# A decoder layer on one core: each tile's sums two slots behind its weights instead of one

## Chip, core and metric

One core of one Trainium2 chip runs the whole layer as one program. The metric is the device time of that program in microseconds, the median of several runs. The kernel before was measured in three runs.

## What is computed

The input is 128 sequences of 64 positions with 128 features (8192 rows), and a context of the same shape. Three blocks follow one another, with the rows of one feeding the next:

```python
x = layernorm(x + retention(x))        # 16 heads of 8, scores * decay mask, no softmax,
                                       # result normalised, times sigmoid gate, times Wo
x = layernorm(x + cross_attention(x, ctx))   # softmax over 64 keys
x = layernorm(x + ffn(x))
# ffn: causal self attention (softmax), h = layernorm(x + o)*g1 + b1,
#      top 2 of 8 experts (128 -> 512 -> 128, gelu), layernorm(h + moe)*g2 + b2
```

## The kernel before, in words

Rows are handled in 64 tiles of 128 rows (two sequences each), four tiles to a group (`GT = 4`), so 16 groups for each of the three attentions: 48 groups, 192 tiles. The list `STREAM` puts the 48 groups in one row: 16 of retention ("ret", groups 0 to 15), 7 of cross attention (16 to 22), then self and cross by turns from group 23 on (self at the odd groups 23 to 39, cross at the even ones to 40), and self alone from 41 to 47.

The order of the work is written out by hand. Time is cut into slots; slot `s` belongs to group `g = s // 4` and has a place `k = s % 4` in it. In each slot the functions `sp_slot`, `pe_slot`, `act_slot`, `pool_slot` and `dve_slot` append the instructions of that slot to each engine's queue. Engines run their own queues in order, and semaphores (`f_...`) make them wait for each other. Below, "weights(k)" means the weights step that stands in the slot with that `k`, and so on.

What an engine does in the slots that matter here:

- TensorE (`pe_slot`): for softmax groups the scores for the row maxima five slots behind (`pe_scores`, L453 and L468), a piece of the group's projections (`pe_first`: at k = 0 the turned rows L520, at k = 1 retention's gate L540, at k = 2 the keys L550, at k = 3 the queries L553), then the turned scores of the tile ten slots behind (`pe_weights`, LT = 10, L490), which wait until the tile before has been read from PSUM (`f_P(n - 1)`), then the sums over the keys of the tile eleven slots behind (`pe_sums`, L513 to L515, with one matmul L446 ahead in retention that only keeps the clock up), and a second piece (`pe_second`: k = 0 the turned maxima L596, k = 1 the turned result L520, k = 2 the output product L615, k = 3 the values L626). In some self groups (`g in CHOSEN`, ten of them from 29 to 47) the router of the experts stands at k = 1 (L575 to L583), and the keys at k = 2 wait for its logits to be copied (`f_lgs`, L906).
- The weights of a tile, `P32`, are written by VectorE in retention (`dve_decayed`, L836) and by ScalarE in softmax groups (`act_weights`, L723). GpSimd then makes the low part `Plo` (`pool_low`, L764), which the sums wait for (`f_Pl(n)`). `P32` and `Plo` have two buffers each, so tile n waits for the sums of tile n - 2.
- After each second tile a result `O` is copied out of PSUM (`results`): by ScalarE in retention (L859), by VectorE in softmax groups (L849 reciprocal, L861 product). The next pair's first sums wait for it (`f_O`).
- VectorE (`dve_slot`), besides: at k = 0 the low parts of the values (`dve_values`: in retention L826 adds the bias, ScalarE casts `Vh` L697, then L830), the maxima (L812), the low parts of keys (k = 2) and queries (k = 3) (L818), the residual (k = 3, L881), moments (`dve_scalars`, L868 and L872) of retention's result `O` at k = 2 and of the rows `xs` at k = 1 or k = 3, the affine step (L886, L888) of a finished self group at k = 1, and the choice of experts (L921 to L938) at k = 2 and, for the second expert, k = 0 of the next group.
- ScalarE: casts and copies of projections (kh L668, qh L675, gate L664, OT L712, mT L704), eight masked copies `Kz` of the keys (L684) in softmax groups, four at k = 2 and four at k = 3, and the normalisations (L729) at k = 0.
- GpSimd (`pool_slot`): at k = 1 the bias on `xs` (L789), at k = 2 the gate product (L792), at k = 3 the inverse deviations of retention's result (`pool_rescale(0, ...)`, L770 to L775), at k = 0 or 1 those of `xs`, and the scatter of routed rows (L782).

After slot 202 the expert phase starts: 135 blocks of 128 rows; the remaining slots of the attention (`behind`) are spread between its first blocks, one in each three.

The lines of the change in the kernel before:

```python
LS, LT = 5, 10
P32 = [sb(f"P32_{p}", [P, H * S]) for p in range(2)]
if 0 <= s - LT - 1 < TILES:
    pe_sums(s - LT - 1)
if k == 3 and begun(g - 3) and kind(g - 3) == "ret":      # pool_slot, after pool_low
    pool_rescale(0, g - 3)
if k == 2 and begun(g - 3) and kind(g - 3) == "ret":      # dve_slot
    dve.wait_ge(*f_O(2 * (g - 3) + 1))
    dve_scalars(0, g - 3, O[(g - 3) % 2])
```

Of the kernel before, what the change touches and what calls it, by code (L numbers as in the profile page):

```python
# [104 lines left out]
def build(nc, x, xt, ctxt, wmats, cols, rows, const_ident, const_masks, const_ids, const_tri, const_rev, const_steps, const_blocks, const_region, const_pads, const_rows, wg, w1, bb1t, w2, bb2, out):  # L105
# [88 lines left out]
    mT = [sb(f"mT{p}", [32, GW], F16) for p in range(2)]  # L194
    P32 = [sb(f"P32_{p}", [P, H * S]) for p in range(2)]
    Plo = [sb(f"Plo{p}", [P, H * S], F16) for p in range(2)]
    rden = [sb(f"rden{p}", [P, 2, 2, 8]) for p in range(2)]
# [125 lines left out]

    LS, LT = 5, 10
    GROUPS = 3 * NG
# [34 lines left out]
    def upper(n):  # L360
        return P32[n % 2][:, :].bitcast(BF16)[:, 1::2]

# [133 lines left out]
    def pe_sums(n):  # L496
        g, t = n // GT, n % GT
        nv = 2 * DH if kind(g) == "ret" else 2 * DH + 1
        if t == 0:
            pe.wait_ge(*f_Vl(g))  # L500
        if t % 2 == 0:
            pe.wait_ge(*f_O(n // 2 - 1))
        if kind(g) == "ret":
            pe_keep_clock(bank[:, PV_BANK, (t % 2) * 256:(t % 2) * 256 + 256], 1)
        pe.wait_ge(*f_Pl(n))
        up, lo = upper(n), Plo[n % 2]
        for c in range(8):
            cs = slice(c * P, (c + 1) * P)
            for b in range(2):
                rows_b = slice(64 * b, 64 * b + 64)  # L510
                at = (t % 2) * 256 + c * 32
                o = bank[:, PV_BANK + b, at:at + nv]
                pe.matmul(o, up[rows_b, cs], Vh[g % 3][rows_b, t, c, 0:nv], start=True, stop=False)  # L513
                pe.matmul(o, lo[rows_b, cs], Vh[g % 3][rows_b, t, c, 0:nv], start=False, stop=False)  # L514
                i = pe.matmul(o[:, 0:2 * DH], up[rows_b, cs], Vl[g % 3][rows_b, t, c, :], start=False, stop=True)  # L515
        i.then_inc(f_PV.of(n), 1)
# [113 lines left out]
    def pe_slot(s):  # L630
        g, k = s // GT, s % GT
        if NG * GT <= s - LS < TILES:
            pe_scores(s - LS)
        if begun(g):
            pe_first(g, k)
        router = k == 1 and g in CHOSEN
        if router and CHOSEN[g] < NG and s - LT - 1 < TILES:
            pe_turn_rows(CHOSEN[g])
        if 0 <= s - LT < TILES:
            pe_weights(s - LT)  # L640
        if 0 <= s - LT - 1 < TILES:
# [78 lines left out]
    def act_weights(n):  # L720
        act.wait_ge(*f_T(n))
        act.wait_ge(*f_PV(n - 2))
        act.activation(P32[n % 2][:, :], bank[:, T_BANK:T_BANK + 2, :].rearrange("p r n -> p (r n)"), ACT.Exp,  # L723
                       scale=SCALE).then_inc(f_P.of(n), 1)
# [7 lines left out]
    def act_slot(s):  # L732
# [11 lines left out]
        if NG * GT <= s - LT < TILES:  # L744
            act_weights(s - LT)
        if 0 <= s - LT - 1 < NG * GT and (s - LT - 1) % 2:
            results(act, s - LT - 1)
        if k == 2 and begun(g) and kind(g) != "ret":
# [12 lines left out]
    def pool_low(n):  # L761
        pool.wait_ge(*f_P(n))
        pool.wait_ge(*f_PV(n - 2))
        pool.tensor_tensor(Plo[n % 2][:, :], P32[n % 2][:, :], upper(n), ALU.subtract).then_inc(f_Pl.of(n), 1)  # L764

# [19 lines left out]
    def pool_slot(s):  # L785
# [7 lines left out]
        if k == 0 and last(g - 5):  # L793
            pool_rescale(1, g - 5)
        if 0 <= s - LT < TILES:
            pool_low(s - LT)
        if k == 3 and begun(g - 3) and kind(g - 3) == "ret":
            pool_rescale(0, g - 3)
        if k == 1 and begun(g - 5) and not last(g - 5):
# [33 lines left out]
    def dve_decayed(n):  # L833
        dve.wait_ge(*f_T(n))
        dve.wait_ge(*f_PV(n - 2))
        dve.tensor_tensor(P32[n % 2][:, :].rearrange("p (h k) -> p h k", k=S),  # L836
                          bank[:, T_BANK:T_BANK + 2, :].rearrange("p r (h k) -> p (r h) k", k=S),
# [103 lines left out]
    def dve_slot(s):  # L941
# [11 lines left out]
        if k == 2 and begun(g):  # L953
            dve_low(g, f_kh, l_K(g - 2), kl, kh, {"ret": "a_bk", "cross": "x_bk", "self": "k_zero"}[kind(g)], f_kl)
        if NG * GT <= s - LT - 1 < TILES and (s - LT - 1) % 2:
            results(dve, s - LT - 1)
        if k == 2 and begun(g - 3) and kind(g - 3) == "ret":
            dve.wait_ge(*f_O(2 * (g - 3) + 1))
            dve_scalars(0, g - 3, O[(g - 3) % 2])

# [3 lines left out]
        if k == 3 and last(g - 4):  # L964
            dve.wait_ge(*f_r(g - 4))
            dve_scalars(1, g - 4, tiles_of(g - 4))
        if s == GT * AT["self", 0]:
            dve_routing_constants()
        if k == 1 and last(g - 5) and s - LT - 1 < TILES:
            dve_affine(g - 5)  # L970
        if k == 1 and g in CHOSEN:
            dve_router(CHOSEN[g])
        if k == 1 and last(g - 5) and s - LT - 1 >= TILES:
            dve_affine(g - 5)
# [101 lines left out]

    BEHIND = TILES + LT + 1
    TABLE_SLOT = TILES + LS + 2
# [371 lines left out]
```

## Time and profile before

| what | value |
|---|---|
| time, median of 3 runs | 1309.25 us (1302.45 to 1314.21) |
| the profiled execution's own time | 1301.31 us |
| its span | 1300.0 us |
| mean granted TensorE clock | 0.869 |
| TensorE matmul / weight load busy | 1057.5 us (81%) / 744.4 us (57%) |
| VectorE, ScalarE, GpSimd busy | 912.2 us (70%), 817.3 us (63%), 922.2 us (71%) |

Times are from the span's start. Retention fills the stretch to about 260 us, cross attention alone to about 450 us, self and cross to about 870 us, the experts to about 1205 us, and the last layernorm the rest. A busy share over the whole span mixes these stages; what a change in one is worth is read from that stage. In a timeline row the bracket tells how long the engine stood idle before it and what ended that; an engine whose rows carry no bracket ran without a break.

### The profile page before, as it was taken

To read this page: it belongs to the slowest core of one execution; us is meant where nothing else is said; L and a number is where in the kernel's file an instruction comes from. 1 tells how busy PE (TensorE), PEld (TensorE's weight loads), DVE (VectorE), ACT (ScalarE), POOL (GpSimd) and SP (SyncE) were. 2 spreads that over 40 slices of the span, in tenths; PEclk is the share of its full clock that TensorE was granted. 3 is DMA by queue.
4 is the path that set the end of the run, shared out by engine and by line. 5 is a ranking of instruction groups with operands and counts; after the bars stand their busy time and mean duration, and the time that the engine had idled before them with its cause. 6 is when DMAs were issued, how large, how long until landed. Compare 5 with 4: busy or idle time off the path is not lost.

```text
span 1300.0 us, 45853 instructions
## 1 busy us (share of the span) xinstructions
PE 1057.5 (81%) x17645; PEld 744.4 (57%) x17645; DVE 912.2 (70%) x2367; ACT 817.3 (63%) x1864; POOL 922.2 (71%) x881
## 2 busy tenths in 40 slices
PE   5888888898989988888888898768898799998340
PEld 2555555554555555555555555557788698997000
DVE  4665565666777788888898888875555466664885
ACT  2345555578898887777777876425555366665355
POOL 3678777776666666777777765886777476675798
PEclk9988888887898999998888997859999799999555
DMA  5455322222222222322222222111222133332453
GB/s 159 111 162 137 112 77 70 64 59 60 68 75 78 77 69 74 83 73 71 82 77 58 64 67 68 54 41 54 65 71 77 56 102 95 96 93 70 128 146 97
DMA packets 132181, 108.61 MB, mean 84 GB/s; under 512 B 19563, under 2 KB 122476, under 8 KB 131932
## 3 DMA queue, kind: packets, MB, share of 16 engines
q1 hardware_dynamic: 123548, 88.29, 24.9%
q0 software_dynamic: 8416, 17.38, 4.1%
q8 instruction: 141, 2.31, 0.8%
q14 instruction: 76, 0.62, 0.2%
HBM read 41.58 MB, written 26.75 MB: 53 GB/s over the span
## 4 chain that ended last, share of the span: by engine, by line
POOL 30%; PE 28%; issue 17%; ACT 11%; DVE 7%; DMA 5%; POOLq 1%; SPq 1%; DVEq 1%; ACTq 0%
POOL Plo L764 13%; PE bank L1188 6%; PE bank L1197 6%; ACT Kz L684 5%; DMA xrow<-block_rows 4%; POOL rstd L773 4%; POOL block_rows L782 2%; ACT P L723 2%; PE bank L550 2%; POOL mrs L1360 2%; PE bank L615 2%; PE bank L553 2%; POOL xs L789 1%; PE bank L446 1%; DVE mx L812 1%
## 5 line engine op out<-in xcount | busy, mean ns | idle before, releaser
L764 POOL TENSOR_TENSOR Plo<-P 128x1024 f16<-128x1024 f32 x192 | 363.8, 1895 | 207.3 <-ACT P L723 135.5
L1240 POOL DMA_INDIRECT expert_rows<-yo,ix x135 | 169.2, 1254 | 93.2 <-DVE ix L1234 58.1
L1211 ACT ACTIVATE G<-bank,we 128x128 f32<-128x128 f32 x540 | 154.2, 368 | 83.9 <-PE bank L1188 83.0
L513 PE MATMUL bank<-Vh,P 64*128 64x17 f16 (+1 forms) x3072 | 141.4, 170 | 52.2 <-POOL Plo L764 50.1
L513 PEld LDWEIGHTS bank<-Vh,P 64*128 64x128 bf16 x3072 | 123.2, 94 | 95.6 <-issue 46.2
L684 ACT ACTIVATE Kz<-kh,col 128x512 f16<-128x512 f16 x256 | 163.3, 716 | 0.1
L782 POOL DMA_INDIRECT block_rows<-xs,slots x128 | 136.8, 1069 | 34.9 <-issue 32.5
L812 DVE TENSOR_REDUCE mx<-bank 128x16 f16<-128x1024 f32 x128 | 156.5, 1223 | 6.9 <-PE bank L468 5.8
L1188 PE MATMUL bank<-hTb,we 128*128 128x128 f32 x1080 | 148.7, 282 | 6.6 <-issue 4.3
L1197 PE MATMUL bank<-we,G 128*128 128x128 f32 x1080 | 148.5, 282 | 1.7 <-ACT G L1211 1.4
L1222 DVE COPY we<-wx 128x1156 f32 x135 | 104.5, 774 | 58.4 <-issue 51.8
L723 ACT ACTIVATE P<-bank 128x1024 f32<-128x1024 f32 x128 | 131.1, 1024 | 19.1 <-PE bank L490 17.8
L1188 PEld LDWEIGHTS bank<-hTb,we 128*128 128x128 f32 x1080 | 136.7, 198 | 7.6 <-issue 5.3
L514 PE MATMUL bank<-Vh,Plo 64*128 64x17 f16 (+1 forms) x3072 | 139.3, 168 | 0.1
L515 PE MATMUL bank<-Vl,P 64*128 64x16 f16 x3072 | 139.2, 167 | 0.2 <-issue 0.2
L1197 PEld LDWEIGHTS bank<-we,G 128*128 128x128 f32 x1080 | 136.2, 198 | 2.4 <-ACT G L1211 1.8
L514 PEld LDWEIGHTS bank<-Vh,Plo 64*128 64x128 f16 x3072 | 124.9, 94 | 0.5 <-issue 0.5
L515 PEld LDWEIGHTS bank<-Vl,P 64*128 64x128 bf16 x3072 | 124.4, 94 | 0.7 <-issue 0.5
L490 PEld LDWEIGHTS bank<-Qz,Kst 64*64 64x64 f16 x3072 | 61.8, 116 | 104.7 <-issue 77.0
L836 DVE TENSOR_TENSOR P<-bank,masks_f 128x1024 f32<-128x1024 f32 x64 | 78.1, 1220 | 60.8 <-PE bank L490 60.8
L446 PE MATMUL bank<-W,ident 128*128 128x256 f32 (+1 forms) x192 | 92.4, 567 | 17.8 <-DVE Vl L830 16.9
L490 PE MATMUL bank<-Qz,Kst 64*64 64x128 f16 x3072 | 86.7, 237 | 9.9 <-DVE P L836 9.0
(187 smaller groups left out, 2194.2 us busy)
## 6 DMA issues: line engine op xcount, KB each, us to landing
Qz<-qh SPq DMA_DIRECT2D x192, 64.0 KB, 2.0
Kst<-kh SPq DMA_DIRECT2D x192, 64.0 KB
xrow<-block_rows SPq DMA_DIRECT2D x135, 65.0 KB
y_t<-expert_rows SPq DMA_DIRECT2D x16, 512.0 KB, 4.2
Qz<-ql SPq DMA_DIRECT2D x96, 64.0 KB, 2.0
Kst<-kl SPq DMA_DIRECT2D x96, 64.0 KB
xT<-xt SPq DMA_DIRECT2D x16, 256.0 KB, 2.7
xs<-x SPq DMA_DIRECT2D x16, 256.0 KB, 3.5
```

The source lines that it names most:

```text
L513: pe.matmul(o, up[rows_b, cs], Vh[g % 3][rows_b, t, c, 0:nv], start=True, stop=False)
L514: pe.matmul(o, lo[rows_b, cs], Vh[g % 3][rows_b, t, c, 0:nv], start=False, stop=False)
L515: i = pe.matmul(o[:, 0:2 * DH], up[rows_b, cs], Vl[g % 3][rows_b, t, c, :], start=False, stop=True)
L684: i = act.activation(Kz[g % 2][:, slot, :], kh[g % 2][:, :], ACT.Identity, scale=column(f"slot{slot}"))
L723: act.activation(P32[n % 2][:, :], bank[:, T_BANK:T_BANK + 2, :].rearrange("p r n -> p (r n)"), ACT.Exp, scale=SCALE).then_inc(f_P.of(n), 1)
L764: pool.tensor_tensor(Plo[n % 2][:, :], P32[n % 2][:, :], upper(n), ALU.subtract).then_inc(f_Pl.of(n), 1)
L782: pool.indirect_dma_start(buf[:, :], bass.IndirectOffsetOnAxis(slots[i % 2][:, u:u + 1], 0), xs[:, i * GT + t, :], None).then_inc(l_rows.o ...
L812: dve.tensor_reduce(columns, bank[:, S_BANK:S_BANK + 2, :].rearrange("p r (j i k) -> p r j i k", i=2, k=S), AX_X, ALU.max, negate=True).th ...
L1188: i = pe.matmul(bank[:, 2 + p, c * P:(c + 1) * P], we[b][:, W1 + c * P:W1 + (c + 1) * P], hTb[p][:, :], start=True, stop=True)
L1197: i = pe.matmul(bank[:, 4 + p, 0:P], G[b][:, c, :], we[b][:, W2 + c * P:W2 + (c + 1) * P], start=c == 0, stop=c == FC - 1)
L1211: i = act.activation(G[b][:, c, :], bank[:, 2 + p, c * P:(c + 1) * P], ACT.Gelu_apprx_tanh, bias=we[b][:, B1 + c:B1 + c + 1])
L1240: pool.indirect_dma_start(ydst[:, :], bass.IndirectOffsetOnAxis(ix2[s % 4][:, :], 0), yo[s % 4][:, :], None).then_inc(b_sc.of(s), 16)
```

## The change

A tile's sums move one slot back (`LP = 12`, two slots behind its weights), and with them the copies of the result, which now stand at k = 1 and k = 3 instead of k = 0 and k = 2. `P32` and `Plo` get a third buffer, and tile n waits for the sums of tile n - 3. VectorE's moments of retention's result go from k = 2 to the end of k = 3, and GpSimd's deviations of it from the end of k = 3 to the start of k = 0 of the next group. The expert phase starts one slot later in the list.

```diff
-    LS, LT = 5, 10
+    LS, LT, LP = 5, 10, 12
-    P32 = [sb(f"P32_{p}", [P, H * S]) for p in range(2)]
-    Plo = [sb(f"Plo{p}", [P, H * S], F16) for p in range(2)]
+    P32 = [sb(f"P32_{p}", [P, H * S]) for p in range(3)]
+    Plo = [sb(f"Plo{p}", [P, H * S], F16) for p in range(3)]
@@ pe_slot (its router conditions alike)
-        if 0 <= s - LT - 1 < TILES:
-            pe_sums(s - LT - 1)
+        if 0 <= s - LP < TILES:
+            pe_sums(s - LP)
@@ act_weights, dve_decayed, pool_low
-        act.wait_ge(*f_PV(n - 2))
+        act.wait_ge(*f_PV(n - 3))
@@ act_slot, dve_slot
-        if 0 <= s - LT - 1 < NG * GT and (s - LT - 1) % 2:
-            results(act, s - LT - 1)
+        if 0 <= s - LP < NG * GT and (s - LP) % 2:
+            results(act, s - LP)
@@ pool_slot
+        if k == 0 and begun(g - 4) and kind(g - 4) == "ret":
+            pool_rescale(0, g - 4)
         if 0 <= s - LT < TILES:
             pool_low(s - LT)
-        if k == 3 and begun(g - 3) and kind(g - 3) == "ret":
-            pool_rescale(0, g - 3)
@@ dve_slot
-        if k == 2 and begun(g - 3) and kind(g - 3) == "ret":
-            dve.wait_ge(*f_O(2 * (g - 3) + 1))
-            dve_scalars(0, g - 3, O[(g - 3) % 2])
...
+        if k == 3 and begun(g - 3) and kind(g - 3) == "ret":
+            dve.wait_ge(*f_O(2 * (g - 3) + 1))
+            dve_scalars(0, g - 3, O[(g - 3) % 2])
-    BEHIND = TILES + LT + 1
+    BEHIND = TILES + LP
```

VectorE's queue in retention, from the weights at k = 2 of a group to the low parts of the values at k = 0 of the next one, before:

```order
L836 TENSOR_TENSOR P_0<-bank,masks_f 128x1024
L818 SCALAR_TENSOR_TENSOR kl<-bank,col,kh 128x512
L868 BN_STATS st<-O 128x6 x4
L872 BN_AGGR mv<-st 128x2 x4
L881 TENSOR_TENSOR xs<-bank,xs 128x4x128
L836 TENSOR_TENSOR P_1<-bank,masks_f 128x1024
L818 SCALAR_TENSOR_TENSOR ql<-bank,col,qh 128x512
L826 TENSOR_TENSOR V<-bank,row 128x512
L830 TENSOR_TENSOR Vl<-V,Vh 128x512
```

The same piece of VectorE's queue in the changed kernel:

```order
L836 TENSOR_TENSOR P_1<-bank,masks_f 128x1024
L818 SCALAR_TENSOR_TENSOR kl<-bank,col,kh 128x512
L881 TENSOR_TENSOR xs<-bank,xs 128x4x128
L836 TENSOR_TENSOR P_2<-bank,masks_f 128x1024
L818 SCALAR_TENSOR_TENSOR ql<-bank,col,qh 128x512
L868 BN_STATS st<-O 128x6 x4
L872 BN_AGGR mv<-st 128x2 x4
L826 TENSOR_TENSOR V<-bank,row 128x512
L830 TENSOR_TENSOR Vl<-V,Vh 128x512
```

The moments of O (L868, L872) moved from between the keys and the residual to right ahead of the values (L826).

VectorE's queue in a cross group behind a routed self group (groups 30, 32 and so on), from the maxima at k = 0 to the affine step at k = 1, before (L849 and L861 are the copy of the result, L921 to L938 the choice of the second expert, L886 and L888 the affine step):

```order
L812 TENSOR_REDUCE mx<-bank 128x8x2
L849 RECIPROCAL rden<-bank 128x32
L861 TENSOR_TENSOR O<-bank,rden 64x16x8 x4
L921 TENSOR_REDUCE m<-lg 128x4
L923 TENSOR_TENSOR eq<-lg,m 128x32
L926 TENSOR_TENSOR pr<-eq,rev 128x32
L928 TENSOR_REDUCE r<-pr 128x4
L930 TENSOR_TENSOR chosen<-rev,r 128x4x8
L938 TENSOR_REDUCE chosen<-chosen 128x8
L812 TENSOR_REDUCE mx<-bank 128x8x2
L886 TENSOR_TENSOR xs<-xs,row 128x4x128
L888 TENSOR_TENSOR xs<-xs,row 128x4x128
```

The same piece in the changed kernel:

```order
L812 TENSOR_REDUCE mx<-bank 128x8x2
L921 TENSOR_REDUCE m<-lg 128x4
L923 TENSOR_TENSOR eq<-lg,m 128x32
L926 TENSOR_TENSOR pr<-eq,rev 128x32
L928 TENSOR_REDUCE r<-pr 128x4
L930 TENSOR_TENSOR chosen<-rev,r 128x4x8
L938 TENSOR_REDUCE chosen<-chosen 128x8
L812 TENSOR_REDUCE mx<-bank 128x8x2
L849 RECIPROCAL rden<-bank 128x32
L861 TENSOR_TENSOR O<-bank,rden 64x16x8 x4
L886 TENSOR_TENSOR xs<-xs,row 128x4x128
L888 TENSOR_TENSOR xs<-xs,row 128x4x128
```

The copy of the result moved from ahead of the choice to behind the maxima of k = 1.

## Rows read from the trace of the kernel before

**Rows 1.** Waits over the span: engine, line, released by: us, times, longest.
```profile
PE bank L513 <- POOL Plo L764: 50.1, 52, 2.7
```

**Rows 2.** Timeline, one retention group: start, us, engine, line, operation, out<-in [idle before<-releaser].
```profile
152.21 1.22 DVE L836 TENSOR_TENSOR P<-bank,masks_f 128x1024 f32<-128x1024 f32 x1
160.24 1.27 POOL L792 TENSOR_TENSOR OT<-OT,gate 128x512 f32<-128x512 f32 x1
161.66 1.13 PE L615 MATMUL bank<-W,OT 128*128 128x128 f32 x8 [0.46 <-POOL OT L792]
165.26 1.16 PE L626 MATMUL bank<-W,xT 128*128 128x128 f32 x8
166.46 0.69 DVE L826 TENSOR_TENSOR V<-bank,row 128x512 f32<-128x512 f32 x1 [0.41 <-PE bank L626]
168.50 1.22 DVE L836 TENSOR_TENSOR P<-bank,masks_f 128x1024 f32<-128x1024 f32 x1
```

**Rows 3.** Timeline, retention, copies of a result and its moments.
```profile
143.62 1.07 ACT L859 COPY O<-bank 64x128 f32<-64x128 f32 x4 [1.79 <-PE bank L515]
144.72 0.87 DVE L868 BATCH_NORM_STATS2 st<-O 128x6 f32<-128x128 f32 x4 [1.18 <-ACT O L859]
145.92 0.66 DVE L881 TENSOR_TENSOR xs<-bank,xs 128x512 f32<-128x512 f32 x1
151.91 1.07 ACT L859 COPY O<-bank 64x128 f32<-64x128 f32 x4 [0.35 <-PE bank L515]
```

**Rows 4.** Two retention groups as windows: length, PE, PEld, DVE, ACT, POOL busy, PEclk, DMA, GB/s.
```profile
150.16:166.46 16.30, 14.14 (x298) 8.47 (x300) 10.39 (x26) 8.72 (x21) 13.06 (x15) 0.90 0.30 82
132.29:150.16 17.87, 15.49 (x298) 9.50 (x299) 10.49 (x25) 8.61 (x21) 13.77 (x15) 0.81 0.36 108
```

**Rows 5.** Timeline, group 34 (cross) behind the routed self group 33.
```profile
556.07 1.20 DVE L861 TENSOR_TENSOR O<-bank,rden 64x128 f32<-64x128 f32 x4
557.77 1.92 POOL L764 TENSOR_TENSOR Plo<-P 128x1024 f16<-128x1024 f32 x1
558.19 1.55 DVE L930 TENSOR_TENSOR chosen<-rev,r 128x32 bf16<-128x32 f32 x1
559.84 0.19 PE L513 MATMUL bank<-Vh,P 64*128 64x17 f16 x2 [2.61 <-POOL Plo L764]
561.78 0.69 ACT L712 ACTIVATE OT<-bank,col 128x512 f32<-128x512 f32 x1 [0.91 <-PE bank L520]
562.02 3.82 DVE L888 TENSOR_TENSOR xs<-xs,row 128x512 f32<-128x512 f32 x1
562.24 1.19 POOL L789 TENSOR_TENSOR xs<-xs,row 128x512 f32<-128x512 f32 x1
563.38 1.89 POOL L764 TENSOR_TENSOR Plo<-P 128x1024 f16<-128x1024 f32 x1
564.25 0.69 ACT L668 ACTIVATE kh<-bank,col 128x512 f16<-128x512 f32 x1 [1.78 <-PE bank L550]
566.89 0.73 DVE L818 SCALAR_TENSOR_TENSOR kl<-bank,col,kh 128x512 f16<-128x512 f32 x1
568.93 0.69 ACT L675 ACTIVATE qh<-bank,col 128x512 f16<-128x512 f32 x1 [0.64 <-PE bank L553]
573.48 0.69 DVE L830 TENSOR_TENSOR Vl<-bank,Vh 128x512 f16<-128x512 f32 x1 [1.84 <-ACT Vh L697]
```

**Rows 6.** The affine step's second half over the span: ns min/median/max, first and last start.
```profile
L888 DVE TENSOR_TENSOR xs<-xs,row x16: 692/694/3819, 457.4 to 926.5; 128x512 f32<-128x512 f32 x16
```

**Rows 7.** Timeline, group 35 (self, routed), k = 1 and the keys of k = 2.
```profile
577.68 0.20 PE L575 MATMUL bank<-regionb,onesb 1*128 1x64 bf16 x1
579.39 0.18 DVE L906 COPY lg<-bank 128x32 f32<-128x32 f32 x1
579.85 1.12 PE L550 MATMUL bank<-xT,W 128*128 128x512 f32 x2
```

**Rows 8.** Timeline, group 24, the sums at k = 1.
```profile
393.07 0.20 PE L513 MATMUL bank<-Vh,P 64*128 64x17 f16 x2 [0.43 <-POOL Plo L764]
```

More of the change, by code:

```diff
@@ L360, in upper @@
     def upper(n):
-        return P32[n % 2][:, :].bitcast(BF16)[:, 1::2]
+        return P32[n % 3][:, :].bitcast(BF16)[:, 1::2]
     def softmaxed(g):
@@ L505, in pe_sums @@
         pe.wait_ge(*f_Pl(n))
-        up, lo = upper(n), Plo[n % 2]
+        up, lo = upper(n), Plo[n % 3]
         for c in range(8):
@@ L636, in pe_slot @@
         router = k == 1 and g in CHOSEN
-        if router and CHOSEN[g] < NG and s - LT - 1 < TILES:
+        if router and CHOSEN[g] < NG and s - LP < TILES:
             pe_turn_rows(CHOSEN[g])
@@ L640, in pe_slot @@
             pe_weights(s - LT)
-        if 0 <= s - LT - 1 < TILES:
-            pe_sums(s - LT - 1)
-        if router and s - LT - 1 < TILES:
+        if 0 <= s - LP < TILES:
+            pe_sums(s - LP)
+        if router and s - LP < TILES:
             pe_router(CHOSEN[g])
         pe_second(g, k)
-        if router and s - LT - 1 >= TILES:
+        if router and s - LP >= TILES:
             if CHOSEN[g] < NG:
@@ L721, in act_weights @@
         act.wait_ge(*f_T(n))
-        act.wait_ge(*f_PV(n - 2))
-        act.activation(P32[n % 2][:, :], bank[:, T_BANK:T_BANK + 2, :].rearrange("p r n -> p (r n)"), ACT.Exp,
+        act.wait_ge(*f_PV(n - 3))
+        act.activation(P32[n % 3][:, :], bank[:, T_BANK:T_BANK + 2, :].rearrange("p r n -> p (r n)"), ACT.Exp,
                        scale=SCALE).then_inc(f_P.of(n), 1)
@@ L762, in pool_low @@
         pool.wait_ge(*f_P(n))
-        pool.wait_ge(*f_PV(n - 2))
-        pool.tensor_tensor(Plo[n % 2][:, :], P32[n % 2][:, :], upper(n), ALU.subtract).then_inc(f_Pl.of(n), 1)
+        pool.wait_ge(*f_PV(n - 3))
+        pool.tensor_tensor(Plo[n % 3][:, :], P32[n % 3][:, :], upper(n), ALU.subtract).then_inc(f_Pl.of(n), 1)
     def pool_rescale(j, g):
@@ L834, in dve_decayed @@
         dve.wait_ge(*f_T(n))
[L835 to L836 removed]
+        dve.wait_ge(*f_PV(n - 3))
+        dve.tensor_tensor(P32[n % 3][:, :].rearrange("p (h k) -> p h k", k=S),
                           bank[:, T_BANK:T_BANK + 2, :].rearrange("p r (h k) -> p (r h) k", k=S),
@@ L954, in dve_slot @@
             dve_low(g, f_kh, l_K(g - 2), kl, kh, {"ret": "a_bk", "cross": "x_bk", "self": "k_zero"}[kind(g)], f_kl)
-        if NG * GT <= s - LT - 1 < TILES and (s - LT - 1) % 2:
-            results(dve, s - LT - 1)
-        if k == 2 and begun(g - 3) and kind(g - 3) == "ret":
-            dve.wait_ge(*f_O(2 * (g - 3) + 1))
-            dve_scalars(0, g - 3, O[(g - 3) % 2])
+        if NG * GT <= s - LP < TILES and (s - LP) % 2:
+            results(dve, s - LP)
         if k == 1 and begun(g - 5) and not last(g - 5):
@@ L966, in dve_slot @@
             dve_scalars(1, g - 4, tiles_of(g - 4))
+        if k == 3 and begun(g - 3) and kind(g - 3) == "ret":
+            dve.wait_ge(*f_O(2 * (g - 3) + 1))
+            dve_scalars(0, g - 3, O[(g - 3) % 2])
         if s == GT * AT["self", 0]:
             dve_routing_constants()
-        if k == 1 and last(g - 5) and s - LT - 1 < TILES:
+        if k == 1 and last(g - 5) and s - LP < TILES:
             dve_affine(g - 5)
@@ L972, in dve_slot @@
             dve_router(CHOSEN[g])
-        if k == 1 and last(g - 5) and s - LT - 1 >= TILES:
+        if k == 1 and last(g - 5) and s - LP >= TILES:
             dve_affine(g - 5)
```

## The prediction

> **What bounds the kernel now.** I read the waits first. TensorE stands 50.1 us in front of the first sums matmul until GpSimd has the low parts [rows 1]. The change aims at this number, so it is the most that the later sums can save. Then I asked, from the timelines of single groups, whether that wait lies on the path of its stage.
>
> In retention it doesn't. The reader should follow one ring through [rows 2]. Weights P(0) end at 152.21 + 1.22 = 153.43. From there GpSimd works without a break (low parts, bias, low parts, deviations of xs, gate product) until 161.51. The output product starts at 161.66; behind it in TensorE's queue stand queries, weights(3), sums(3) and the values, which start at 165.26. VectorE adds the values' bias at 166.46, ScalarE casts, VectorE subtracts, and the next group's P(0) starts at 168.50: 16.29 us after the last one. No wait of the sums for `Plo` is in this ring; those at k = 0 and 1 lie beside GpSimd's work.
>
> In a cross group behind a routed self group [rows 5] the sums at k = 1 wait 2.61 us, yet VectorE runs without a break from 553.95 (values of group 33) to the query's low part at 571: keys' low part at 566.89, and the queries, which need its bank free, follow; ScalarE gets them at 568.93, then makes P(3), four Kz and the cast Vh, and VectorE's next values start at 573.48. So VectorE sets k = 0 to 2, and ScalarE k = 3. Two of VectorE's steps are held up: L930 takes 1.55 where a step of its size takes about 0.19 (L906's 0.18 [rows 7]) and ends when GpSimd's low parts end (557.77 + 1.92 = 559.69), and L888 takes 3.82 where 0.69 is the median [rows 6], and ends just behind GpSimd's second low parts (563.38 + 1.89 = 565.27).
>
> **Retention: slower.** Sums(3) now precede the copy of O, and the moments of O stand ahead of the values in VectorE's queue. So the values no longer start 1.20 us behind TensorE's value product (165.26 to 166.46), but behind sums, copy and moments. From the start of the copy to VectorE being free is 145.92 - 143.62 = 2.30 [rows 3]. The copy starts about 0.18 behind the end of the sums, where TensorE's next product starts too: at k = 0 the copy stands at 151.91 [rows 3], and TensorE's product had started at 151.73. That makes 2.48 against 1.20: +1.28 a group, in the ring. It happens where moments of O (groups 3 and up) meet values with a bias (up to group 15): 13 times, +16.6 us. GpSimd's deviations of O start as the values do and last 1.8, while P(0) ends 168.50 + 1.22 - 166.46 = 3.26 behind them: covered. Bounds: 0 if the ring has slack I don't see, 13 x 2.48 = 32 if all of it is added.
>
> The clock: groups of 16.30 at a granted clock of 0.90 take turns with groups of 17.87 at 0.81 [rows 4]; the difference, 1.57, is the output product and queries at the lower level of 1.2 GHz instead of 2.4. The sums at k = 1 no longer wait, so TensorE reaches the output product early and stands idle some 3 us until the gate product is done, right ahead of the ring's part on TensorE. If that pulls the clock down in the 6.5 short groups too, it costs 6.5 x 1.57 = 10; if it lifts it in the long ones, -10. I take +5, since the gap lies at the worse place.
>
> **Cross attention, groups 17 to 28: a little faster.** Here values, turned maxima, scores, weights(1), sums(1), turned result, keys form the path, and sums(1) wait 0.43 for `Plo` [rows 8]. Twelve groups: -5 us. Bounds 0 and, doubled, -10.
>
> **Cross groups behind routed ones: faster, but not by the sums' wait.** The copy of O (0.35 + 1.20) leaves k = 0, so the choice starts 1.55 earlier, at about 555.7, and is through before GpSimd's low parts start at 557.77: 1.55 - 0.19 = 1.36 saved. Maxima(1) then end by about 558.2, the copy (sums(1) are done at 558) by 559.9, and the affine step needs 1.4: it ends near 561.3, before GpSimd's bias starts at 562.24, so its 3.82 - 0.69 = 3.13 fall away as well. That puts the keys' low part up to 4.5 us earlier. What is late next is ScalarE: it stood idle 0.91 + 1.78 + 0.64 = 3.3 between the turned result and the queries [rows 5], and some 0.5 of that stays, for weights(2) need the maxima's DMA. I take 2.8. The same is held in the even groups 32 to 46 (in 38, 44 and 46 it is the first half, L886, that is held): eight groups, -22.4 us. Bounds: 0 if GpSimd and VectorE still collide, and -27 with ScalarE's whole idle time.
>
> The SBUF page of the Trainium skill ("SBUF — State Buffer", section "SBUF: two separate sides") says that a Vector instruction with two SBUF inputs and a GpSimd one can't both have the shared pair of ports, and that whichever starts first keeps it for its whole duration. The trace agrees with the first half and not with the second: L888 started 0.22 us ahead of GpSimd's bias, and it was L888 that was held for 3.82 us while the bias took its 1.19 [rows 5]. By the page a start before 562.24 would do; by the rows the step has to be finished by then, which leaves 0.9 us in place of 1.6.
>
> **Routed self groups: slower.** With the copy of O at k = 1, VectorE does maxima (0.61 earlier than before, from 576.2, as the scores are there), the copy (sums(1) end at 577.68, so until 579.3), moments 1.27 and only then the copy of the logits, which ends at about 580.85 instead of 579.57; TensorE's keys, at 579.85 until now, wait for it [rows 7]. ScalarE has no idle time from the keys to the cast of the values, so the whole +1.0 passes: ten groups, +10 us. Bounds 0 and 10 x 1.55 = 15.5.
>
> **Buffers, start and end.** The third buffer keeps the distance: tile n waits for sums that stand one slot later, but of one tile earlier. No gain, no loss. The last sums stand one slot later ahead of the experts: a copy of 1.55 at most, +1.5; the slots that ran between expert blocks run three blocks earlier, with the same instructions: 0.
>
> **Sum.** 16.6 + 5 - 5 - 22.4 + 10 + 1.5 = +5.7 us. Against the profiled execution, 1301.3 + 5.7 = 1307; against the median, 1309.25 + 5.7 = 1315. That execution was quicker than all three timed runs, so I take the middle, 1311. A measurement tells about 1% (13 us) from no change, and this isn't that much.
>
> **Rivals.**
>
> *Slower: VectorE is still held.* Place: the affine step in the even groups 32 to 46. If it starts a microsecond later than worked out (the normalised rows come late, or scores for maxima(1) do), L888 again meets bias and low parts and ends at 565.8 whatever came before. Then the 22.4 stay in: 5.7 + 22.4 = +28, 1337 on the median. For it: it decides on less than a microsecond, and GpSimd's own times shift too. Against: VectorE's queue is fixed, and nothing is added ahead of the affine step.
>
> *Faster: the sums' wait was on the path.* The 50.1 us go and the new order costs little: 1309 - 50 = 1259, or half of it, 1284. For it: it is the plain reading of [rows 1], and TensorE is the busiest engine. Against: GpSimd's ring in retention, VectorE's unbroken run in the cross groups.
>
> *Faster: the clock recovers.* With fewer short waits the clock stays at 2.4 GHz longer: retention -10 instead of +5, cross groups at -27: 16.6 - 10 - 5 - 27 + 10 + 1.5 = -14, 1295. Against: in retention, idle time is gathered, not removed.
>
> *The change doesn't reach the time.* Moments and copies find cover in both stages and VectorE's gain is taken by ScalarE: 1309.
>
> **How the numbers follow.** Forecast 0.38, VectorE still held 0.28, the wait was on the path 0.10, clock recovers 0.14, no effect 0.10. Around the forecast the bounds of the terms give 1296 to 1326. With cases of both signs close by, the range reaches from the faster rivals' middle to the slower one: 1286 to 1338. Faster by over 1%: 0.10 and most of 0.14, 0.23. Slower by over 1%: 0.28 and some of the forecast, 0.34. Within 1%: 0.43.
>
> **What would show it.** Right: TensorE's wait for `Plo` nearly gone; retention groups of 17.6 us and more, with a VectorE wait for ScalarE's copy of O ahead of the moments and an idle gap of some 3 us ahead of the output product; L888 at 0.69 in the even groups 32 to 44 and those groups near 17 us instead of 19.5; keys of routed groups waiting for the logits. Wrong: retention groups at 16.3 (the ring isn't the one told), L888 or L886 still at 3 us or more, or routed groups still at 16.1. The forecast falls if the two stages don't move against each other.

## The result and the profile after

The changed kernel takes 1334.6 us (median of 10 runs, 1323.7 to 1345.0), the kernel before beside it 1305.2 us (10 runs): ratio 1.021, interval 1.017 to 1.025. It is slower by 2.1%. The profiled execution took 1331.75 us (span 1330.4), at a mean granted clock of 0.855 where it was 0.869. The forecast was 1311 with a range of 1286 to 1338: the time lies in the range, but its size is that of the slower rival, and the forecast's own sum (+5.7 us) was too small by 25 us.

The wait that the change aims at is gone. Waits of the changed kernel (engine, line, released by: us, times, longest):

```profile
PEld bank L513 <- POOL Plo L764: 4.8, 16, 0.3
...
PE bank L446 <- DVE Vl L830: 33.6, 30, 2.7
DVE mx L812 <- PE bank L468: 31.0, 26, 2.3
PE bank L490 <- DVE P L836: 28.0, 16, 2.6
...
PE bank L550 <- DVE lg L906: 14.0, 10, 2.0
PE bank L453 <- DVE mx L812: 10.6, 7, 3.0
```

TensorE's matmuls no longer have a row for this wait, where [rows 1] has 50.1 us; only the weight loads ahead of them (PEld) still wait, 4.8 us in all. The other lines show what took its place. The same lines of the kernel before:

```profile
PEld bank L513 <- POOL Plo L764: 39.0, 56, 1.4
...
PE bank L446 <- DVE Vl L830: 16.9, 23, 0.9
PE bank L490 <- DVE P L836: 9.0, 15, 1.3
...
PE bank L453 <- DVE mx L812: 5.3, 8, 2.3
PE bank L550 <- DVE lg L906: 0.9, 1, 0.9
```

TensorE's waits for `Vl`, `P`, `mx` and `lg` went from 32.1 to 86.2 us: +54.1, against 50.1 saved. The list nearly balances, and the profiled execution is still 30 us longer (TensorE's busy time rose by 8.1, the rest of its span by 22.3), so the profile must be read by stage. The starts of `Vl` (one in each group) give the places. After minus before, in us, one profiled execution of each:

| stretch | forecast | measured |
|---|---|---|
| to the end of group 15 (retention) | +21.6 | +15.3 |
| group 16 | 0 | +0.9 |
| groups 17 to 28 (cross attention alone, then by turns) | -5 | -1.3 |
| group 30 | 0 | -0.3 |
| even groups 32 to 46 | -22.4 | -15.6 |
| routed groups 29 to 47 | +10 | +29.2 |
| behind group 47, with the experts | +1.5 | +2.3 |
| sum | +5.7 | +30.4 |

**Retention** in the changed kernel, timeline of VectorE (start, us, engine, line, operation, out<-in, [idle before<-releaser]) from one group's values to the next one's weights:

```profile
178.25 1.22 DVE L836 TENSOR_TENSOR P<-bank,masks_f 128x1024 f32<-128x1024 f32 x1
...
192.57 0.87 DVE L868 BATCH_NORM_STATS2 st<-O 128x6 f32<-128x128 f32 x4 [0.61 <-ACT O L859]
193.47 0.38 DVE L872 BATCH_NORM_AGGREGATE mv<-st 128x2 f32<-128x6 f32 x4
193.77 0.66 DVE L826 TENSOR_TENSOR V<-bank,row 128x512 f32<-128x512 f32 x1
195.17 0.69 DVE L830 TENSOR_TENSOR Vl<-V,Vh 128x512 f16<-128x512 f32 x1 [0.74 <-ACT Vh L697]
195.78 1.22 DVE L836 TENSOR_TENSOR P<-bank,masks_f 128x1024 f32<-128x1024 f32 x1
```

The values (L826) no longer wait for TensorE, as in [rows 2]; they stand behind moments that wait 0.61 for ScalarE's copy. TensorE's value product starts at 191.29, so V follows it by 2.48 (it was 1.20), which is the forecast's own number. P(0) to P(0) is 17.53. Windows of this group and the next (length, PE, PEld, DVE, ACT, POOL busy, PEclk, DMA, GB/s) answer to [rows 4]:

```profile
178.25:195.78 17.53, 14.16 (x290) 8.65 (x290) 10.49 (x27) 8.61 (x21) 13.25 (x15) 0.90 0.27 78
195.78:215.40 19.62, 16.41 (x290) 9.91 (x290) 10.55 (x27) 8.61 (x21) 13.30 (x15) 0.74 0.25 70
```

A group at the clock of 0.90 has become longer by the 1.25 of the ring, and the low-clock group has grown from 17.87 to 19.62, but from group 5 to 15 it is every third one, where it was every second. The gap ahead of the output product is there as well:

```profile
187.69 1.13 PE L615 MATMUL bank<-W,OT 128*128 128x128 f32 x8 [0.98 <-POOL OT L792]
```

**Self and cross by turns.** Group 33 (routed) and the start of 34 in the changed kernel, TensorE first, then VectorE:

```profile
557.54 1.90 PE L446 MATMUL bank<-W,ident 128*128 128x512 f32 x2 [1.08 <-DVE Vl L830]
559.91 0.64 PE L468 MATMUL bank<-Kz,qh 64*64 64x512 f16 x4
566.03 1.10 PE L550 MATMUL bank<-xT,W 128*128 128x512 f32 x2 [1.35 <-DVE lg L906]
```

```profile
556.80 0.69 DVE L830 TENSOR_TENSOR Vl<-bank,Vh 128x512 f16<-128x512 f32 x1 [1.43 <-ACT Vh L697]
560.68 1.23 DVE L812 TENSOR_REDUCE mx<-bank 128x16 f16<-128x1024 f32 x1 [2.05 <-PE bank L468]
562.63 0.36 DVE L849 RECIPROCAL rden<-bank 128x32 f32<-128x32 f32 x1 [0.72 <-PE bank L515]
563.02 1.20 DVE L861 TENSOR_TENSOR O<-bank,rden 64x128 f32<-64x128 f32 x4
565.71 0.18 DVE L906 COPY lg<-bank 128x32 f32<-128x32 f32 x1
568.02 0.75 DVE L818 SCALAR_TENSOR_TENSOR kl<-bank,col,kh 128x512 f16<-128x512 f32 x1 [0.55 <-ACT kh L668]
...
569.12 1.77 DVE L926 TENSOR_TENSOR pr<-eq,rev 128x32 f32<-128x32 f32 x1
...
576.92 0.69 DVE L830 TENSOR_TENSOR Vl<-bank,Vh 128x512 f16<-128x512 f32 x1
579.54 0.19 DVE L930 TENSOR_TENSOR chosen<-rev,r 128x32 bf16<-128x32 f32 x1
584.18 3.44 DVE L886 TENSOR_TENSOR xs<-xs,row 128x512 f32<-128x512 f32 x1
```

The same group before:

```profile
537.89 0.69 DVE L830 TENSOR_TENSOR Vl<-bank,Vh 128x512 f16<-128x512 f32 x1 [1.84 <-ACT Vh L697]
543.81 0.18 DVE L906 COPY lg<-bank 128x32 f32<-128x32 f32 x1
...
549.13 0.19 DVE L926 TENSOR_TENSOR pr<-eq,rev 128x32 f32<-128x32 f32 x1
553.95 0.69 DVE L830 TENSOR_TENSOR Vl<-bank,Vh 128x512 f16<-128x512 f32 x1 [0.25 <-ACT Vh L697]
...
538.63 1.13 PE L446 MATMUL bank<-W,ident 128*128 128x512 f32 x2
540.10 0.41 PE L468 MATMUL bank<-Kz,qh 64*64 64x512 f16 x4
544.25 1.13 PE L550 MATMUL bank<-xT,W 128*128 128x512 f32 x2
```

The group took 16.06 and takes 20.12. From `Vl` to the keys (L550) it was 6.36 and is 9.23 (+2.87); from the keys to the next `Vl` 9.70, now 10.89 (+1.19).

The first part has two roots. The copy of the logits L906 stands behind the copy of O and the moments, as forecast. But the maxima are not early, as the forecast had them: the head of the group runs at TensorE's lower level (L446 1.90 where it was 1.13, L468 0.64 where it was 0.41), so the scores end 3.75 behind `Vl`, where it was 2.62, and the sums that the copy needs come 0.72 after VectorE is free. What TensorE did ahead of L446: it stood idle 1.08, waiting for `Vl`.

The second part is the choice of the first expert, at k = 2. It took 0.19 in L926 and takes 1.77. The copy of O no longer stands ahead of it, so it meets GpSimd's low parts:

```profile
568.90 1.94 POOL L764 TENSOR_TENSOR Plo<-P 128x1024 f16<-128x1024 f32 x1 [1.37 <-ACT P L723]
```

From `kl` on VectorE has no gap, so the 1.58 (1.77 - 0.19) lie on the way to `Vl`, which now starts straight behind the moments, while ScalarE's `Vh` had been ready since 575.74; before, it was `Vh` that `Vl` waited for, by 0.25. All ten routed groups hold this choice for 1.65 to 1.77 us at L926 or L930; before, none did, and none does in the kernels whose softmax sums stand one slot behind (runs 2, 3 and 10). What left k = 0 of the even groups came back at k = 2 of the odd ones.

In group 34 the choice is no longer held, as forecast (L930 0.19, where [rows 5] had 1.55). It isn't through before GpSimd's low parts, though: L930 starts at 579.54, 0.03 ahead of them. The affine step still is held (L886, above):

```profile
584.02 1.19 POOL L789 TENSOR_TENSOR xs<-xs,row 128x512 f32<-128x512 f32 x1
585.16 1.90 POOL L764 TENSOR_TENSOR Plo<-P 128x1024 f16<-128x1024 f32 x1
```

L886 started 0.16 behind the bias and ended at 587.62. The SBUF page of the Trainium skill ("SBUF — State Buffer", section "SBUF: two separate sides") would have it held here, since GpSimd began first, and this row agrees, though the hold lasted over the low parts behind the bias as well; [rows 5] had the same hold with VectorE 0.22 ahead. The step starts 7.26 behind `Vl`, as before (7.28), where the forecast had 5.95: here too the head of the group ran at the lower level (L446 took 1.54), so the scores for maxima(1) came late. Over the even groups 32 to 46 the affine step was held in all eight before, by 22.5 us beyond its own 0.69, and is held in four now (34, 38, 44, 46), by 8.0. The difference, 14.5, is nearly the -15.6 of the table. The 1.36 a group that the choice no longer loses aren't seen on top: the next maxima wait for scores instead (at 580.87, idle 0.82 until L468).

### The profile page after: what moved, and what is told of

Read it like the earlier page. It is cut to its first block, busy times and chain, and to the rows that moved or that the text cites. A ratio compares the mean times of both kernels' runs of the same rounds, so it can differ in the third digit from the quotient of the medians.

```text
span 1330.4 us, 45854 instructions
## 1 busy us (share of the span) xinstructions
PE 1065.6 (80%) x17645; PEld 748.9 (56%) x17645; DVE 903.2 (68%) x2367; ACT 818.7 (62%) x1864; POOL 921.4 (69%) x881
## 4 chain that ended last, share of the span: by engine, by line
PE 33%; POOL 19%; issue 14%; ACT 13%; DVE 12%; DMA 5%; SPq 1%; DVEq 1%; POOLq 1%; ACTq 0%
ACT Kz L684 6%; PE bank L1188 5%; PE bank L1197 5%; POOL Plo L764 4%; DMA xrow<-block_rows 3%; PE bank L446 3%; PE bank L553 3%; PE bank L550 3%; POOL rstd L773 3%; PE bank L615 2%; DVE st L868 2%; POOL mrs L1360 2%; POOL block_rows L782 2%; ACT P L723 2%; DVE O L861 2%
## 5 line engine op out<-in xcount | busy, mean ns | idle before, releaser
L723 ACT ACTIVATE P<-bank 128x1024 f32<-128x1024 f32 x128 | 131.1, 1024 | 22.5 <-PE bank L490 22.5
L490 PEld LDWEIGHTS bank<-Qz,Kst 64*64 64x64 f16 x3072 | 65.0, 122 | 127.4 <-issue 82.8
L446 PE MATMUL bank<-W,ident 128*128 128x256 f32 (+1 forms) x192 | 97.3, 594 | 33.9 <-DVE Vl L830 33.6
L490 PE MATMUL bank<-Qz,Kst 64*64 64x128 f16 x3072 | 90.9, 245 | 30.0 <-DVE P L836 28.0
```

Source lines behind the costliest of these rows:

```text
L490: i = pe.matmul(bank[64 * b:64 * b + 64, T_BANK + r, j * P:(j + 1) * P], Kst[g % 2][64 * r:64 * r + 64, j, at:at + S], Qz[g % 2][64 * r:64 ...
L723: act.activation(P32[n % 3][:, :], bank[:, T_BANK:T_BANK + 2, :].rearrange("p r n -> p (r n)"), ACT.Exp, scale=SCALE).then_inc(f_P.of(n), 1)
```

## The experiments

All ratios are to the kernel before, with their 95% intervals; stretches are differences of the starts of `Vl`, from one profiled execution of each kernel.

**1, 2. Each half alone.** A tile's sums are put 11 or 12 slots behind its own slot, by its stage.

```diff
+    LAGS = (11, 12)      # ret_one_slot; (12, 11) in soft_one_slot
+    def summed(s):
+        return [n for n in (s - 12, s - 11) if 0 <= n < TILES and s - n == LAGS[n >= NG * GT]]
-        if 0 <= s - LP < TILES:
-            pe_sums(s - LP)
+        for n in summed(s):
+            pe_sums(n)
...
```

Copies follow the sums. In `ret_one_slot` moments and deviations of retention's result go back to k = 2 and k = 3 as well.

> The changed kernel with retention put back: the 64 retention tiles are summed one slot behind their weights, moments of O at k = 2 again; softmax tiles two slots behind. Theory (two losses that don't touch each other: the values behind the moments in retention, and the routed self groups' head): retention groups at 16.3 and 17.9 by turns, the softmax part as in the changed kernel, so 15 us of the 30 gone: about 1.1% slower than before, near 1320. Rival 1 (the softmax part carries the whole loss, since a wait given back in retention would be lost elsewhere): no change from the changed kernel, ratio 1.02. Rival 2 (the clock after retention is what hurts the routed groups): the whole 30 us go, ratio 1.00.

> The other half: retention as in the changed kernel (two slots), softmax tiles one slot behind as before. Theory: retention groups at 17.55 and 19.6, routed self groups back at 16.06 and the cross groups behind them at 19.5: 15 us over the kernel before, ratio 1.012. If the two halves are independent, the losses of this run and of the one with retention put back add up to those of the change (about 30 us). Rival: most of the loss sits in softmax, ratio 1.00 here.

Measured: 1.014 (1.009 to 1.019) with retention as before, 1.019 (1.014 to 1.023) with softmax as before. Each half loses by itself. In the traces the changed half costs 13.3 us in `soft_one_slot` (to the end of group 15) and 13.9 in `ret_one_slot` (groups 16 to 47); in the changed kernel the same stretches cost 15.3 and 12.8. So the loss has two places. But the part that was put back is slow as well: in `ret_one_slot` retention took 10.3 us longer than before and the experts 7.2, in `soft_one_slot` the softmax groups 9.7. That may be why the halves come to 3.2% and the whole to 2.1%. The 10.3 look like that execution's own, which was the slowest of the four: with the same retention, runs 3 and 8 end group 15 at +1.8 and -0.4.

In `soft_one_slot` the routed groups 31 to 39 are back at 16.06 to 16.16, and the affine step is held in all eight even groups, as before. The even groups take 20.1 to 21.5 where they took 19.1 to 22.0, at a mean granted clock of 0.78 instead of 0.85; whether the change in retention does this, or the execution, isn't shown. Sizes of single parts are therefore good to some ten us only.

**3. The third buffer alone.**

```diff
-    P32 = [sb(f"P32_{p}", [P, H * S]) for p in range(2)]
+    P32 = [sb(f"P32_{p}", [P, H * S]) for p in range(3)]
-        act.wait_ge(*f_PV(n - 2))
+        act.wait_ge(*f_PV(n - 3))
...
```

> The kernel before with three buffers for weights and low parts and nothing else. Theory: the wait for a free buffer never ends last, so 0 us, ratio 0.998 to 1.002. Rival (P or Plo wait for the sums of two tiles ago in the cross groups where the sums are late): 1 to 2 us less for each of eight cross groups, ratio 0.99.

Measured: 0.9995 (0.9976 to 1.0014). Buffers bring nothing and cost nothing.

**4, 5. Are the moments in retention's ring?** One run moves them behind the values' bias, between L826 and L830; one does the four statistics twice (the second time into a spare tile).

```diff
# moments_behind_values, in dve_values (the same three lines at k == 3 go)
+        if begun(g - 3) and kind(g - 3) == "ret":
+            dve.wait_ge(*f_O(2 * (g - 3) + 1))
+            dve_scalars(0, g - 3, O[(g - 3) % 2])
# moments_twice, at k == 3
+            for t in range(GT):
+                dve.bn_stats(junk[:, t, :], O[(g - 3) % 2][:, t, :])
```

> The changed kernel with VectorE's moments of O between the values' bias (L826) and their low parts (L830), where VectorE waits 0.74 us for ScalarE's cast anyway. Theory (the ring through the values carries retention's loss): the values start 1.2 us behind the product again, moments put 1.27 - 0.74 = 0.5 into the ring, so short retention groups of 16.8 instead of 17.55: 13 x 0.75 = 10 us less than the changed kernel, about 1324, ratio to before 1.014. Rival (the sums' place on TensorE makes the loss, not the moments): groups stay at 17.55 or above, ratio 1.02.

> The changed kernel with retention's first statistics (four BN_STATS, 0.86 us) done a second time ahead of the real ones, into a tile that nobody reads. Theory (moments of O stand in the ring that sets retention's groups): each short group grows by 0.87, from 17.55 to 18.4, 13 groups = 11 us over the changed kernel. Rival (the moments lie beside GpSimd's work, and something else makes 17.55): groups stay at 17.55.

Doubling 0.87 us of statistics made short groups 18.32 instead of 17.55 (+0.77), and the end of group 15 is 12.9 us later (11 expected); ratio 1.037 (1.027 to 1.047). So moments stand in the ring. Moving them behind the bias missed: 1.026 (1.021 to 1.031), with a shortest group of 17.20 and not 16.8, and most from group 8 on at 18.2 to 19.4. GpSimd shows why, in the timeline of that kernel:

```profile
101.43 0.51 POOL L770 TENSOR_SCALAR ve<-mv 128x4 f32<-128x4 f32 x1 [1.25 <-DVE mv L875]
...
103.32 0.20 POOL L775 TENSOR_TENSOR nmr<-mv,rstd 128x4 f32<-128x4 f32 x1
103.47 1.89 POOL L764 TENSOR_TENSOR Plo<-P 128x1024 f16<-128x1024 f32 x1
```

The deviations wait for the moments and end at 103.5, when P(0) has been ready for 0.5 us (VectorE finished it at 102.98). That is about the 0.4 between 16.8 and 17.20: what VectorE gives, GpSimd takes, and the ring goes over from one to the other. Retention as a whole ends as late as in the changed kernel (+14.9 us against +15.3), so what makes this kernel slower still isn't retention: 7.2 us of it lie behind group 47, and why wasn't found.

**6, 7. The two roots in the routed groups.** One run keeps the clock at the group's head with three more matmuls, which compute nothing that is used; one copies the logits ahead of the moments of `xs`.

```diff
# head_clock, pe_slot, k == 0
+            if 22 <= g and GT * g - LP < TILES:
+                pe_keep_clock(bank[:, PV_BANK, 256:512], 3)
# router_early, dve_slot, ahead of dve_scalars(1, ...)
+        early = k == 1 and g in CHOSEN and not last(g - 5)
+        if early:
+            dve_router(CHOSEN[g])
...
```

> The changed kernel with three 256-column matmuls (about 1.05 us) more on TensorE at k = 0 from group 22 on, in the gap of 1.1 us ahead of the wait for the values' low parts; their output is overwritten by later sums. Theory (a granted clock of half speed at the head of the group, L446 taking 1.5 to 1.9 us instead of 1.12, costs 1.4 us in each routed self group and pushes the affine step of the next group into GpSimd's bias): L446 at 1.12 in most groups, routed groups from 19.5 to 18.1, ten groups and some of the held affine steps = 14 us or more under the changed kernel. Rival (the clock falls later in the same group all the same, since the idle time is only spread differently): no change within 5 us, L446 at full speed but other products slow.

> The changed kernel with VectorE's router step (among it the copy of the logits, L906) ahead of the moments of xs in routed self groups. Theory (keys wait 1.35 us for the logits): the keys' wait falls to 0.1, nine or ten groups = 12 us under the changed kernel, ratio to before 1.012. Rival (VectorE's maxima of k = 2 are what ends last anyway): no change.

Measured: 1.015 (1.005 to 1.025) and 1.017 (1.008 to 1.027). Both intervals take in the 1.021 of the changed kernel, so that either is a gain is read from the traces alone: each removes its wait and gets half of its price. Waits for `Vl` and for the logits, first `head_clock`, then `router_early` (lines are shifted by 2 in the first):

```profile
PE bank L550 <- DVE lg L908: 13.7, 10, 1.7
PE bank L453 <- DVE mx L814: 7.8, 4, 3.7
PE bank L446 <- DVE Vl L832: 6.2, 4, 2.1
```

```profile
PE bank L446 <- DVE Vl L830: 33.3, 30, 2.7
PE bank L453 <- DVE mx L812: 20.3, 12, 3.0
PE bank L550 <- DVE lg L906: 2.3, 2, 2.0
```

`head_clock` has 27 us fewer in front of L446, a granted clock of 0.93 in the stretch 450 to 860 us (0.88 in the changed kernel), no held affine step in the even groups 32 to 46, and is 6.9 us ahead at group 47 (14 expected). `router_early` brings the routed groups from some 19.5 to 17.9, but six of the eight even ones return to 19.4 to 20.6: now their affine step meets GpSimd's bias and low parts again, in seven of eight by 1.2 to 2.9 us (L453 waits 20.3 instead of 10.6 for the maxima queued behind it). In both kernels the choice at k = 2 still has a step of 1.65 to 1.78. `router_early` is 5.8 us ahead at group 47 (12 expected).

**8. Retention as before, softmax as changed, with both mends.**

> Retention put back to one slot, and in softmax groups both the three matmuls at the head and the router ahead of the moments. Theory (the three losses are separate): from +18 us of the run with retention put back, 14 and 12 fall away: 8 us under the kernel before, ratio 0.994. Rival (the two remedies act on one and the same wait): 6 us over before, ratio 1.004 or more.

Measured: 0.9905 (0.9866 to 0.9944), 1293.6 us. This is faster than the kernel before. Between the starts of `Vl` in groups 15 and 47 it is 28.3 us quicker than run 1, which has the same sums, while each mend alone brought 6.9 and 5.8: together they bring more than their sum. That the later sums pay with both roots gone is not shown in full, since the two mends were not tried on the kernel before. What the trace shows is the gain in the even groups, which no kernel with one slot has. Routed groups are mostly at 18.0 (16.06 before), even ones at 16.0 to 16.2 where they took 19.1 to 22: neither half of the affine step is held in groups 32 to 46, nor the choice at k = 0. At group 47 it is 14.8 us ahead of before, of which the experts' part gives 8.6 back; why wasn't found.

**9, 10, 11. GpSimd's bias out of the ring.** In all three `k == 1` becomes `k == 3` ahead of the bias L789, so in retention it stands where GpSimd waits for P(3) anyway.

```diff
# pool_slot
-        if k == 1 and begun(g) and kind(g) != "self":
+        if k == 3 and begun(g) and kind(g) != "self":
             ...
             pool.tensor_tensor(tiles_of(g), tiles_of(g), brow(...), ALU.add)
```

> The changed kernel with GpSimd's bias on xs (L789, 1.18 us) at the head of k = 3 instead of k = 1; the work is the same. In retention GpSimd stands idle 1.99 us there (ahead of Plo at 191.38), and at k = 1 the bias lies between two low parts, in the chain from P(0) to the gate product. Theory (the ring of retention runs through GpSimd's queue): the gate product comes 1.15 us earlier, the output product's idle time of 0.98 goes, short groups take 16.6 instead of 17.55, 14 x 0.98 = -13.7 us, ratio to before 1.011. The affine step of the even groups 32 to 46 then meets only the low parts, which may give up to 1 us more in some. Rival (the ring runs through TensorE or ScalarE there, GpSimd's gap is beside it): short groups stay at 17.5, ratio 1.021.

> The kernel before with the same move of GpSimd's bias from k = 1 to the head of k = 3 (idle there: 2.11 us). Theory: TensorE waits only 0.46 us ahead of the output product (its own queue from the first sums on ends just before), so short groups go from 16.30 to 15.84 and the 14 groups save 6.5 us: ratio 0.995. If TensorE's sums, which wait for low parts, move up as well, as far as 15.15 and -16 us, 0.988. Rival (no GpSimd in the ring): 1.000.

> The faster version of the runs so far (retention one slot behind, softmax groups two slots, the keep-clock matmuls and the early copy of the logits; ratio 0.990) with the same move of the bias. Theory: retention is that of before, so it saves the same 6.5 us: ratio 0.985. Rival: 0.990 if GpSimd isn't in the ring, and above it if the bias at k = 3 delays low parts of the softmax groups, where GpSimd's idle time at that place is smaller.

| kernel | ratio | interval | same kernel with the bias at k = 1 |
|---|---|---|---|
| `bias_late` (the changed kernel) | 1.007 | 1.004 to 1.011 | 1.021 |
| `before_bias_late` | 0.988 | 0.981 to 0.996 | 1 |
| `ret_one_both_bias_late` | 0.981 | 0.973 to 0.988 | 0.9905 |

One moved instruction of 1.18 us brings 1.0 to 1.4% in each; in the last the two intervals just touch. GpSimd and TensorE in `bias_late`, one retention group:

```profile
190.66 3.79 POOL L764 TENSOR_TENSOR Plo<-P 128x1024 f16<-128x1024 f32 x2 [1.16 <-DVE P L836]
...
196.31 1.27 POOL L792 TENSOR_TENSOR OT<-OT,gate 128x512 f32<-128x512 f32 x1
...
199.65 1.19 POOL L789 TENSOR_TENSOR xs<-xs,row 128x512 f32<-128x512 f32 x1
```

```profile
193.96 1.92 PE L550 MATMUL bank<-xT,W 128*128 128x512 f32 x2
196.37 1.22 PE L446 MATMUL bank<-W,ident 128*128 128x256 f32 x2
198.23 1.16 PE L615 MATMUL bank<-W,OT 128*128 128x128 f32 x8
```

Two low parts run back to back, and the output product starts with no idle time ahead of it (0.98 in the changed kernel). TensorE's own queue is the end now, with keys (1.92) and L446 (1.22) at its lower level. Groups 7 to 14 all take 16.7 to 17.0; the turns of 17.5 and 19.6 are gone. The end of group 15 is 13.5 us earlier than in the changed kernel (13.7 expected, by groups of 16.6). In `before_bias_late` retention gives only 3.8 us of the 11 to 13 that are gained by the end (groups 5 to 15 take 16.64 on average instead of 17.16); most of the rest comes from group 29 on. So the ratio is the expectation's second number, 0.988, but not by its route, in which retention alone saved 16 us. In the even groups L888's longest time fell from 3.82 to 2.69 us and L886's from 4.15 to 3.03, some 1.13 less where the bias lasts 1.19:

```profile
L888 DVE TENSOR_TENSOR xs<-xs,row x16: 692/693/2686, 453.0 to 915.0; 128x512 f32<-128x512 f32 x16
```

This row answers to [rows 6]. The last kernel has the lowest median, 1286.2 us, but its interval overlaps that of `before_bias_late`, which has nothing but the moved bias: between the two nothing is decided.

In the last kernel the expected saving didn't come where it was expected. Its retention ends 2.1 us later than in run 8, with a steady 17.07 from group 6 on. GpSimd is out of the ring there, for no output product of these groups waits for it; but all of them run at TensorE's lower level (its lines are shifted by 6):

```profile
180.26 2.07 PE L621 MATMUL bank<-W,OT 128*128 128x128 f32 x8
```

In a short group of the kernel before it took 1.13 [rows 2]. The granted clock of groups 5 to 15 is 0.82 on average, 0.89 in run 8. What the bias gave to the ring, the lower level took back. The 7 us that this kernel's profiled execution is shorter than run 8's lie in later stretches, 4.5 of them in the experts' part.

**How far the stretches hold.** Kernels with the same queues in a stretch show the scatter of single executions, as differences from `before`:

| stretch | as in the kernel before | as in the changed kernel |
|---|---|---|
| to the end of group 15 | -0.4, +1.8, +10.3 (runs 8, 3, 1) | +15.3, and +13.3, +14.4, +15.5 (runs 2, 6, 7) |
| groups 17 to 28 | +3.8, +4.2 (runs 2, 3) | -1.3, and +1.5, +0.8, +1.2 (runs 1, 4, 5) |
| even groups 32 to 46 | +6.1, -2.1 (runs 2, 3) | -15.6, and -15.1, -20.5, -13.2 (runs 1, 4, 5) |
| routed groups 29 to 47 | -2.7, -1.3 (runs 2, 3) | +29.2, and +28.3, +33.3, +24.0 (runs 1, 4, 5) |

Behind group 47, where all kernels run the same experts, it is between 0.0 and +9.7. So the signs in retention, in the even and in the routed groups are safe, and the one in groups 17 to 28 isn't. What doesn't scatter at all is the place of the hold: with softmax sums two slots behind (nine kernels) the choice at k = 2 is held in all ten routed groups and the one at k = 0 in none of the even groups 32 to 46; with one slot (four kernels) it is none of ten and all of eight.

## Why the prediction was right and wrong

**What bounds the kernel: right.** The 50.1 us of [rows 1] went, and the time went up. The wait lay beside other work in retention and in the cross groups. Runs 4, 5 and 9 show retention's ring where the prediction drew it: through VectorE's moments and values, and through GpSimd.

**Retention, ring term: right.** 1.28 a group forecast, 17.54 - 16.29 = 1.25 measured, and run 5 shows the moments in it.

**Retention, clock term: too high.** +5 forecast. Groups 5 to 15 take 18.30 on average, before 17.16: 1.14 each, slightly below the ring term, so the clock cost nothing that shows over it; a microsecond either way is within the scatter. Low-clock groups are longer, but rarer. The granted clock of these groups did fall, from 0.86 to 0.80. The gap stands ahead of L615 as forecast, but at 0.98 in place of 3 us: TensorE's keys wait 0.52 for ScalarE's gate, run at the lower level (2.07) and fill the rest.

**Cross attention: not decided.** -1.3 of -5. The sums' wait of 0.43 [rows 8] is gone in these groups, but kernels with the same queues there lie up to 4 us apart, so neither the forecast nor 0 is ruled out.

**Even groups: right in kind, two thirds of the size.** -15.6 of -22.4. The second expert's choice at k = 0 is no longer held. The affine step still is in four of eight, since it starts when GpSimd's bias does. That is the slower rival's mechanism, and its condition too (in group 34 the scores for maxima(1) came late), decided on less than a microsecond, as it said; it came true by a third, not in full. In run 6, with the head of the group at the full level, no affine step is held in groups 32 to 46.

**Routed groups: the step that failed.** +10 forecast, +29.2 measured. The step read "VectorE does maxima (0.61 earlier than before, from 576.2, as the scores are there)", and stopped at the keys. Two things were missed. The maxima were not early: the head of the group ran at TensorE's lower level, and scores and sums(1) came late, so that L906's delay is 2.99 in group 33 (from 5.92 to 8.91 behind `Vl`) and not 1.28; that is the +2.87 of the keys. And the choice of the first expert at k = 2, which the step didn't look at, also loses the copy ahead of it and falls beside GpSimd's low parts: +1.19. The prediction saw just this for the choice at k = 0, and took the gain there without asking where the same code stands a second time. Runs 6 and 7 each remove one root and get half of its price. Run 8, with both and retention as before, turns the sign: 1.014 in run 1 becomes 0.9905, though the choice at k = 2 is still held in all ten groups. What that hold costs alone was not tried: the trace shows it on the path in group 33.

**Buffers and end: right.** 0.9995 in run 3, and +2.3 us behind group 47 for +1.5.

So the likeliest case was too quick because one term was put at a third of its size. The slower rival's time of 1337 is close to 1334.6, but its cause is not what made it: its 22.4 us account for 6.8, and the routed groups for 19.2, while retention was put 6.3 too high. That the measured time lies inside the range is luck in that sense: the range reached that far for another reason.

Left open: why the part behind group 47 takes up to 9.7 us longer in some executions (8.6 in run 8, 4.1 in run 11), what the hold at k = 2 costs alone, and what the two mends would bring without the later sums.

## What to carry to other kernels

A wait that is moved away from one engine is worth reading by stage: draw the ring of that stage, and look at what each moved instruction now stands ahead of, at each place where it stands, not only where the wait was. Where the engine of the ring has idle time at another place of the round, one instruction moved into it (here GpSimd's bias, from k = 1 to k = 3) can bring more than a deeper pipeline: alone it gave 0.988 where the deeper pipeline gave 1.021. Two mends that each return half may turn a loss into a gain together, so try the pair before the change is given up, and try it on the kernel before as well, or the gain can't be told from the change's own.

## What was not expected of the hardware

- GpSimd's short operations stretch beside VectorE: `ve` took 0.51 instead of 0.23 us at 101.43 in run 4.
- VectorE's two-input steps were held behind GpSimd's from either side: 3.82 us when started 0.22 ahead [rows 5], 3.44 when started 0.16 behind, and 1.13 less at the longest when the bias is elsewhere. But not each time: L930, started 0.03 ahead of low parts, took its 0.19.
- The granted clock took another pattern over retention's groups in each kernel. In the profiled execution before, low and high took turns; in the changed kernel it was two high and one low; in run 9 groups 7 to 14 were nearly equal, and the one from 164.22 to 181.14 had a granted clock of 0.80. The mean time of groups 5 to 15 was 17.16, 18.30 and 17.20. The pattern before is not fixed by the queues: run 8, with the same ones, doesn't take turns (17.90, 17.72, 16.29, 16.54, 16.71, 18.44 us for groups 5 to 10) and has a mean of 17.12.
